# Leaving PSUM in two steps: a copy and a logarithm first, inverse and product later, in a fused attention and FFN kernel on 8 cores

### Which function is being tuned?

```python
def layer(x):                                     # x: 1 x 8192 x 2048, float32
    x = x + layernorm(attn(layernorm(x)))
    x = x + layernorm(ffn(layernorm(x)))
    return x

def attn(h):                                      # 32 heads of 64: 30 local, 2 global
    q, k, v = h @ Wq.T, h @ Wk.T, h @ Wv.T
    q, k = rope(q), rope(k)
    out_local = sliding_window(q, k, v, 1024)     # queries by blocks of 1024, keys from 512 before
    out_global = causal(q, k, v)
    return concat(out_local, out_global) @ Wo.T + bo

def ffn(h):                                       # w1, w2: 5632 x 2048, w3: 2048 x 5632
    quant = lambda w: clip(round(w / (mean(abs(w)) + 1e-8)), -1, 1)
    hidden = sigmoid(h @ quant(w1).T) * (h @ quant(w2).T)
    return hidden @ quant(w3).T
```

### What was edited?

A local run's values are now copied from pAV to a buffer in SBUF by VectorE while ScalarE takes the logarithm of pDN, and TensorE waits for these two. ScalarE's exponential comes behind the scores of the next block, and VectorE's product, from the buffer, two blocks after the copy. The buffer lies in three places in turn, in memory that is not in use at the time, so two loads of the output weights and one value group get a wait. The global pair's last inverse and product go through the same later step. In the plan, statistics and sums of absolute values move to other blocks, NABS falls from 50 to 45, and the five sums are made in the first stage of the FFN with those that were there. In the output projection pair 14 comes last, and only it waits for the last product.

```diff
-NABS = 50
+NABS = 45
@@ plan()
-                at += [(4, "stat", t + 2), (6, "stat", t + 3), (7, "stat", t),
-                       (8, "stat", t + 1), (11, "norm", t), (13, "norm", t + 1),
+                at += [(5, "stat", t + 2), (6, "stat", t + 3), (7, "stat", t),
+                       (10, "stat", t + 1), (11, "norm", t), (13, "norm", t + 1),
                        (14, "norm", t + 2), (16, "norm", t + 3)]
...
-        sums = {0: (), 1: ((6, 4), (10, 4), (13, 4)), 6: (), 7: (),
-                9: ((1, 4), (3, 4), (5, 4), (10, 4)),
+        sums = {0: (), 1: ((5, 4), (8, 4), (13, 4)), 6: (), 7: (),
                 13: [(i, k % 2) for k, i in enumerate((4, 5, 6, 7, 8, 10, 11, 12))],
                 14: [(i, k % 2) for k, i in enumerate((1, 3, 5, 7))]}
         for p1 in (10, 11, 12):
-            sums[p1] = ((14, 0), (17, 1))
-        for i, k in sums.get(p, ((1, 4), (3, 4), (5, 4), (10, 4), (12, 4))):
+            sums[p1] = ((15, 0), (17, 1))
+        for i, k in sums.get(p, ((1, 4), (3, 4), (9, 4), (12, 4))):
...
-NITER = NBLOCK + 4
+NITER = NBLOCK + 5
+PORDER = [x for x in WORDER if x != 14] + [14]
...
+        RUNBUF = [AB32[:, 15360:15872], AB32[:, 10240:10752], MID32[:, 1792:2304]]
+        def runbuf(r):
+            slot = [p for p in range(NPAIR) if BASE[p] <= RUNS[r][2]][-1]
+            return RUNBUF[0 if slot < 10 else 1 if slot < 14 else 2]
+        AVS = lambda r: runbuf(r)
+        def left(r):
+            return v_nrm.at(r if RUNS[r][0] == 15 else ("left", r))
+        def chains(b):
+            return [(r, p, qc) for r, p, qc in ended(b) if p < 15 or r == LASTG[qc]]
@@ TensorE: values(), output projection
                     if s.i == 0 and s.run:
-                        t.wait_ge(*v_nrm.at(s.run - 1))
+                        t.wait_ge(*left(s.run - 1))
+                        if RUNS[s.run - 1][0] < 15:
+                            t.wait_ge(*a_den.at(("left", s.run - 1)))
...
-            t.wait_ge(*v_nrm.at(len(RUNS) - 1))
-            for i, pc in enumerate(WORDER):
-                if i % 2 == 0:
-                    t.wait_ge(*l_wo[i // 2].at("all"))
+            t.wait_ge(*left(len(RUNS) - 1))
+            t.wait_ge(*a_den.at(("left", len(RUNS) - 1)))
+            for i, pc in enumerate(PORDER):
+                if i == 0 or WORDER.index(pc) // 2 != WORDER.index(PORDER[i - 1]) // 2:
+                    t.wait_ge(*l_wo[WORDER.index(pc) // 2].at("all"))
+                if pc == 14:
+                    t.wait_ge(*v_nrm.at(len(RUNS) - 1))
@@ VectorE: leave(), end of each block
                 if p < 15:
-                    v.wait_ge(*a_den.at(r))
-                    v.tensor_tensor(attn(p, qc), pAV[:], REC, ALU.mult).then_inc(*v_nrm.up(r))
+                    v.wait_ge(*EV.last)
+                    v.tensor_copy(AVS(r), pAV[:]).then_inc(*v_nrm.up(("left", r)))
                     return
-                v.wait_ge(*t_av.at(RUNS[r][2]))
...
+                for r, p, qc in chains(b - 2):
+                    v.wait_ge(*a_den.at(r))
+                    v.wait_ge(*EV.last)
+                    v.tensor_tensor(attn(p, qc), AVS(r) if p < 15 else GAO(qc), REC,
+                                    ALU.mult).then_inc(*v_nrm.up(r if p < 15 else ("g", qc)))
@@ ScalarE
-            def inverse(den, key):
-                if EA.last is not None:
-                    a.wait_ge(*EA.last)
-                a.activation(REC, den, AF.Ln).then_inc(*a_den.up())
+            def inverse(r):
                 a.wait_ge(*EA.last)
-                a.activation(REC, REC, AF.Exp, scale=-1.0).then_inc(*a_den.up(key))
+                a.activation(REC, REC, AF.Exp, scale=-1.0).then_inc(*a_den.up(r))
...
-                        inverse(pDN[:], r)
-                        used = r
+                        a.activation(REC, pDN[:], AF.Ln).then_inc(*a_den.up(("left", r)))
...
+                for r, p, qc in chains(b - 1):
+                    if p == 15:
+                        a.wait_ge(*v_nrm.at(r))
+                        a.wait_ge(*v_nrm.at(used))
+                        a.activation(REC, GAD(qc), AF.Ln).then_inc(*a_den.up())
+                    inverse(r)
+                    used = r if p < 15 else ("g", qc)
```

More of the change, by code:

```diff
@@ L601, in values @@
                                      start=(s.i == 0), stop=s.last, tile_position=(0, h * 64))
-                i.then_inc(*t_av.up(n // 2))
+                i.then_inc(*t_av.up(s.n // 2))
             def turned(b, i):
@@ L667, in wo_product @@
                                 wo_t(pc)[:, hs * 512:(hs + 1) * 512],
-                                start=(pc == WORDER[0]), stop=(pc == WORDER[15]))
-            t.wait_ge(*v_nrm.at(len(RUNS) - 1))
-            for i, pc in enumerate(WORDER):
-                if i % 2 == 0:
-                    t.wait_ge(*l_wo[i // 2].at("all"))
+                                start=(pc == PORDER[0]), stop=(pc == PORDER[15]))
+            t.wait_ge(*left(len(RUNS) - 1))
[5 more added lines that the diff above has]
+                    t.wait_ge(*v_nrm.at(len(RUNS) - 1))
                 for g in range(6):
@@ L681, in _ @@
                 t.wait_ge(*v_wo.at(("add", g - 6)))
-                for pc in WORDER:
+                for pc in PORDER:
                     m = wo_product(g, pc)
@@ L815, in leave @@
             def leave(r, p, qc):
+                v.wait_ge(*t_av.at(RUNS[r][2]))
                 if p < 15:
-                    v.wait_ge(*a_den.at(r))
-                    v.tensor_tensor(attn(p, qc), pAV[:], REC, ALU.mult).then_inc(*v_nrm.up(r))
+                    v.wait_ge(*EV.last)
+                    v.tensor_copy(AVS(r), pAV[:]).then_inc(*v_nrm.up(("left", r)))
                     return
-                v.wait_ge(*t_av.at(RUNS[r][2]))
                 if r == FIRSTG[qc]:
@@ L861, in _ @@
                     leave(r, p, qc)
[L862 to L866, removed]
                 for g in DONE.get(b - 1, []):
@@ L1081, in value @@
                 if len(g.kind) == 2:
+                    if g.p == 10:
+                        a.wait_ge(*v_nrm.at([r for r in range(len(RUNS))
+                                             if RUNS[r][0] < 10][-1]))
                     dst = AB[:, 24576 + kt0(g) * 128:24576 + kt0(g) * 128 + 512]
@@ L1169, in _ @@
                         rstd(("g", x))
[L1170 to L1175, removed]
             def gamma(m, src):
@@ L1282, in _ @@
                             g.wait_ge(*v_ln.at(("xlt", "g", 55)))
+                        if x in (10, 14):
+                            g.wait_ge(*v_nrm.at([r for r in range(len(RUNS))
+                                                 if RUNS[r][0] < 14][-1]))
                         g.dma_start(wo_t(x), d_wo.ap()[x, :, :]).then_inc(
```

### Where does the old version spend its time?

One profiled execution on the slowest core, in us unless ns is written; L12 is line 12 of the kernel. 1 busy time (PEld: TensorE's weight loads), 2 busy tenths in 40 slices (PEclk: granted clock), 3 DMA queues, 4 the chain that ended last, 5 costly groups with the idle time before them and its releaser, 6 DMA issues.

```text
span 2068.7 us, 37288 instructions; the slowest of 8 cores (2049.6 to 2068.7 us)
## 1 busy us (share of the span) xinstructions
PE 1973.8 (95%) x13894; PEld 1004.3 (49%) x13894; DVE 1279.9 (62%) x1688; ACT 760.5 (37%) x1011; POOL 145.0 (7%) x224
## 2 busy tenths in 40 slices
PE   3899999999999999999799999999999999999998
PEld 3455555555555555554344444444444444444443
DVE  5766567775557666655256666663888885344546
ACT  5456666666676666674533311112000000000000
POOL 0111101111111111111100000000000000000000
PEclk7999999999999999999999999999999999999999
DMA  9544655654445534549834899895899994447725
GB/s 266 166 133 139 181 183 164 198 154 118 117 152 158 173 86 132 159 129 235 203 143 168 283 323 336 294 355 195 290 323 326 322 345 148 156 161 236 254 82 203
DMA packets 86941, 423.32 MB, mean 205 GB/s; under 512 B 8048, under 2 KB 8304, under 8 KB 49136
## 3 DMA queue, kind: packets, MB, share of 16 engines
q1 hardware_dynamic: 76208, 383.72, 53.1%
q0 software_dynamic: 10560, 37.23, 10.4%
HBM read 437.69 MB, written 16.78 MB: 220 GB/s over the span
## 4 chain that ended last, share of the span: by engine, by line
PE 84%; DVE 7%; DMA 5%; ACT 2%; issue 2%; DVEq 0%; ACTq 0%; POOL 0%; SPq 0%; POOLq 0%
PE pSA L716 8%; PE pSB L716 7%; PE pT L553 7%; PE pG L553 6%; PE pT L548 4%; PE pG L548 4%; PE pAV L595 4%; PE pAV L716 4%; PE pT L716 4%; PE pDN L716 4%; PE pG L716 4%; PE pDN L599 3%; PE pSA L736 3%; DMA AB<-w_t 3%; PE pSB L736 3%; PE pSA L577 2%
## 5 line engine op out<-in xcount | busy, mean ns | idle before, releaser
L1151 ACT ACTIVATE MID<-pSA,BIA 128x1024 bf16<-128x1024 f32 x212 | 222.0, 1047 | 239.1 <-PE pSA L577 205.1
L1151 ACT ACTIVATE MID<-pSB,BIA 128x1024 bf16<-128x1024 f32 (+1 forms) x212 | 207.3, 978 | 0.0
L806 DVE TENSOR_REDUCE AS<-XA 128x1 f32<-128x2048 f32 x82 | 186.2, 2279 | 0.0
L553 PE MATMUL pT<-XA,WQS 128*128 128x512 bf16 x720 | 180.4, 382 | 1.1 <-DVE MID L797 1.1
L716 PE MATMUL pSA<-MID,WQS 128*128 128x512 bf16 x736 | 162.6, 379 | 0.0
L599 PE MATMUL pDN<-MID,ONB 128*64 128x512 bf16 (+3 forms) x848 | 151.3, 359 | 0.0
L716 PE MATMUL pSB<-MID,WQS 128*128 128x512 bf16 x672 | 148.6, 379 | 0.0
L595 PE MATMUL pAV<-MID 128*64 128x512 bf16 (+1 forms) x600 | 109.2, 364 | 21.4 <-DVE AB L828 11.4
L548 PE MATMUL pG<-WQS,XA 128*128 128x128 bf16 x1984 | 127.1, 219 | 2.3 <-DVE MID L797 2.3
L553 PE MATMUL pG<-XA,WQS 128*128 128x512 bf16 x512 | 125.8, 380 | 2.3 <-ACT XA L1101 2.3
L1113 ACT ACTIVATE AB<-pSA 128x1024 bf16<-128x1024 bf16 x110 | 112.8, 1025 | 39.0 <-PE pSA L611 38.9
(11 more groups left out here) (260 smaller groups left out, 3250.2 us busy)
## 6 DMA issues: line engine op xcount, KB each, us to landing
XA<-w_t SPq DMA_DIRECT2D x145, 1024.0 KB, 10.2
XS<-w_t SPq DMA_DIRECT2D x56, 1024.0 KB, 7.4
AB<-w_t SPq DMA_DIRECT2D x32, 1024.0 KB, 7.3
AUX<-w_t SPq DMA_DIRECT2D x31, 1024.0 KB, 6.4
AB<-x_glob SPq DMA_DIRECT2D x28, 1024.0 KB, 6.5
XS<-x_glob SPq DMA_DIRECT2D x14, 1024.0 KB, 6.8
AUX<-x_glob SPq DMA_DIRECT2D x14, 1024.0 KB, 8.2
WQS<-wk_t POOLq DMA_DIRECT2D x16, 512.0 KB, 8.1
```

Of the source, the lines that this page charges most:

```text
L553: i = t.matmul(pF[g.index % 2], wd, x, start=(dc == 0), stop=(dc == NDC - 1))
L806: v.tensor_reduce(AS[:, col:col + 1], src, axes, ALU.add, apply_absolute_value=True).then_inc(*v_abs.up(key))
L1151: a.activation(EX3(n)[:, :, s.o:512], pS3[n % 2][:, :, s.o:512], AF.Exp, bias=(bg_c if s.p == 15 else bl_c)(s.qc, s.kt), scale=0.125).then ...
```

### How fast was the old version?

| | |
|---|---|
| time, median of 3 runs (lowest to highest) | 2213.77 us (2068.27 to 2390.14) |
| profiled execution, own time | 2070.45 us |
| its span on the slowest core (core 5) | 2068.7 us |
| spans of the 8 cores | 2049.6 to 2068.7 us |
| granted TensorE clock, mean of each core | 0.986 to 0.993 |
| TensorE busy | 1973.8 us (95%) |
| VectorE busy | 1279.9 us (62%) |
| ScalarE busy | 760.5 us (37%) |
| GpSimd busy | 145.0 us (7%) |
| HBM read / written | 437.69 MB / 16.78 MB |
| chain that ended last | PE 84%, DVE 7%, DMA 5%, ACT 2% |

### Did it help?

The kernel now needs 1.1% less time.

The changed kernel takes 2045.6 us (median of 4 runs, 2044.1 to 2047.3). On a later chip job the kernel before had a median of 2067.3 us. The ratio is 0.989, with a 95% interval of 0.987 to 0.992: about 22 us less, between 17 and 27. The range of 2040 to 2068 us holds the time, but the forecast saving of 13.5 us was too small by 9 us and lies outside the interval. In some executions of the kernel before, the cores of one die had a lower granted clock and the time was longer (hence its median of 2213.77 us); none of them is in the ratio.

The account below looks back on a forecast made before the run. The prediction took TensorE to bound the kernel nearly everywhere, busy for 1973.8 of 2068.7 us. Its terms, 9 + 4 + 1.5 - 1 = 13.5 us off about 2068, gave 2054 us, with a range of 2040 to 2068.

Parts of the forecast that it names:

- The clock: Around 1000 to 1020 us, at a granted clock of 0.83, a shorter hole gives back perhaps 1 to 2 us.
- The long middle: Long middle of the attention: most of TensorE's 10.7 us waiting for additions and 1.5 us for the product goes, about 9 us.
- what is added: Called cheap: thirty VectorE copies in a stage with room; five sums of 2.28 us and 5 MB of loads in up projection.
- The end of the attention: A late local run's end (3.1 us) and the output projection's start (2.9 us): about 4 us of these 6.0 go.
- The five sums more in the FFN: Five sums and their loads move to the up projection, where TensorE was always busy: expected to cost 0 to 2 us.
- The way to 2084 us: Strongest way to a slower kernel: up projection waits 15 us for 5.2 MB more, attention gains nothing; about 2084 us.

### Why the direction was right and the size was not

The prediction was that moving statistics behind a run's end, a copy and logarithm side by side, and a later last product would take waits from TensorE, 13.5 us in sum. The kernel became faster by 22 us.

- **The main cause.** TensorE, which bounds the kernel, stood still less in the attention stage (11.8 us less in the mean of the cores), and its granted clock fell less often there (5.7 us). Both parts of the change do this. Moving two statistics of each pair behind a run's end, alone in the kernel before, gave 14 us (ratio 0.993). The new way of leaving PSUM with the new start of the output projection, alone, gave 12 us (0.994). Both with the rest of the change gave 22 us (0.989). Their gains overlap a little: the three intervals are too wide to show it, but the mean span of the eight cores, over the executions that the ratios rest on, fell by 10, 10 and 18 us. The sums moved out of the attention added nothing that the times show: the whole new plan gave 0.994 and its two statistics alone 0.993.
- **The clock: 1 to 2 us forecast, 5.7 us measured in the mean. This is the term that failed.** The prediction looked for the clock only at 1000 to 1020 us. It did not look behind the short waits in the middle, where the granted clock (PEclk) went to 0.75 in a 5 us window after waits of 2.32 and 0.91 us. On the slowest core three such dips lay between 100 and 900 us and cost 5.2 us; after, none is left on any core (1.9 us in the mean before). Around the start of the output projection the loss fell from 6.6 to 2.8 us. That it is the standing still which brings the clock down was shown with five holes of up to 4.7 us put into the changed kernel: they cost 20 us of idle time and 14 us of clock in a stretch that had had the full clock before. That shorter waits do it too is read from the traces, where such dips stand behind them.
- **The long middle: 9 us forecast, 9.1 us measured in the mean of the cores, but this is partly luck.** The forecast took most of the 12.2 us that the profiled core waited for additions and products. These waits went entirely, but in the mean they were only 7.8 us. Others that the prediction did not name went too, and one that it put at nothing came. TensorE's waits between 100 and 900 us, means of the eight cores, us:

  | waited for | before | after | two statistics alone | new leaving alone |
  |---|---|---|---|---|
  | additions of the global pair | 6.2 | 0.0 | 0.0 | 2.3 |
  | product (before) or copy (after) out of PSUM | 1.6 | 0.0 | 0.0 | 1.6 |
  | exponentials of the scores | 2.7 | 0.0 | 0.0 | 0.0 |
  | ropes | 3.6 | 0.6 | 5.9 | 0.7 |
  | ScalarE's copies of transposes | 2.4 | 7.2 | 2.4 | 7.4 |
  | all idle time | 18.8 | 9.7 | 10.6 | 14.3 |

  The 4.8 us more for the copies of transposes come only with the new way of leaving, whose exponential on ScalarE stands ahead of them (on the slowest core 12 waits of 0.4 us, each behind such an exponential); the prediction called what is added cheap and looked at VectorE and the loads alone.
- **The end of the attention: 4 us of 6.0 forecast from two waits, none from them on the profiled core and 0.7 in the mean.** The projection's start waits 1.2 instead of 2.9 us, but one run's end at 926 us waits 5.0 us where one had waited 3.1. VectorE's copy stood behind a sum of weights whose tile came 2.90 us late; before, the product stood behind such a sum too, 1.31 us late, and in this part of the plan the sums were not moved. The copy frees TensorE from ScalarE's inverse, not from what is ahead of it in VectorE's queue. All idle time of this stretch fell by 2.7 us in the mean, the clock loss by 3.8. With the old start of the projection put back, a wait longer by 1.4 us cost 4.3 us.
- **The five sums more in the FFN: 0 to 2 us forecast, none measured.** TensorE is busy 50.00 of 50 us at a DMA share of 0.94. From the start of the output projection to the end the kernel with the new plan alone takes 1047.4 us and the one with the two statistics alone, without those sums there, 1047.3 us. The way to 2084 us, a queue of loads that TensorE waits for, did not come.
- **The slowest core.** The metric is the slowest of eight. In the profiled execution its late loads and dips were more than the others had (10.7 us above the mean span before, 5.8 us after); over 30 and 4 executions it is 7.7 and 4.6 us. So about 3 us of the 22 come from cores that are closer together, which the prediction did not count.

Why the additions waited in the middle was not that VectorE is slow (62% busy, 64% after) but the order of its queue: a statistic of 2.5 us stood ahead of them, at 240 us on the profiled core behind a sum whose tile was 7.50 us late. That both parts of the change are needed is shown by undoing each: with the statistics put back alone the changed kernel kept only 11 us of its 22 (0.995), and TensorE waited for the additions again on every core, 2.0 to 4.5 us; with the old way of leaving put back, which is the new plan alone, 13 us are left (0.994). What stays open is by which way the new leaving helps in the middle. VectorE's time in front of the products, 81.9 us on the profiled core, is not it by itself: with the two statistics moved alone it was 92.0 us in the mean (84.2 before) and no wait for the additions or products was left, and with the new leaving alone 55.8 us of standing came in front of the copies instead. ScalarE no longer has the inverse ahead of the scores, which may count as well; no run separates them.

### What carries over to other kernels?

Where TensorE is the bound and waits for another engine in short pieces, look at PEclk in narrow windows behind each wait before pricing it: here the dips made 5.7 of the 17.5 us gained in the attention. In an engine's queue, put what frees a PSUM bank ahead of everything that nobody waits for; in this kernel, moving two statistics of 2.5 us per pair behind it was worth about as much as splitting the exit from PSUM in two. When a step moves to another place in an engine's queue, ask what it now stands ahead of: the exponential moved on ScalarE cost 4.8 us that nobody had priced. In a metric of the slowest core, read the waits on all cores: one core's sum is neither the mean nor the limit.

### What did the runs show of the hardware?

The price of a hole has steps. After waits of 1 to 3 us the clock loss was 0 or 1.7 us: one core of the kernel before had 22.6 us of idle time between 100 and 900 us and no loss, another 22.5 us and 5.2 us. After each of the five longer holes it was about 1.7 or 3.4 us (on core 7 of that run 1.7, 3.4, 1.7, 3.4 and 3.4 us). The Trainium skill, "TensorE: Matmul & The Clock Gate", section "What's actually happening", says that the throttled state, 1.2 GHz, is the default and that activity releases it to 2.4 GHz; by that rule a hole is paid for after it has ended. The trace agrees: in the window after a hole of 4.63 us PEclk is 0.50, with TensorE busy for 4.96 of 5 us.

A third level exists beside 0.50 (1.2 GHz) and 1.00 (2.4 GHz). In the run with holes, core 2 shows

```profile
750.00:800.00 50.00, 49.54 (x366) 24.15 (x368) 27.75 (x52) 27.96 (x36) 5.63 (x9) 0.81 0.32 58
```

at nearly full work, while cores 0 and 1 of the same die have 1.00 in the same stretch, and so has core 7 of the other. The same page of the Trainium skill, section "Seeing it yourself", names a limiter at 13/16 of the clock that takes a whole die once three of its cores do dense matmuls. The level agrees (0.81). The condition does not fit as it is written: here two cores of a die had the level and two had not, and in the profiled executions of the kernel before and of the changed one, whose eight cores all do the same matmuls (TensorE is busy for 95 and 96% of the span), the mean granted clock is 0.986 to 0.996 on every core.
